# Latent attention: the exchanged query rows written by ScalarE instead of projected by TensorE

**Trace summary.** The page is one execution under the profiler, slowest core; times in us unless marked ns, Lnnn a source line. Parts: engine busy times, 40 slices in busy tenths (PEclk is TensorE's granted clock), DMA queues, the critical chain, the costliest instruction groups (busy, mean ns, idle before and its releaser), DMA issues. The chain is left out here.

```text
span 1539.8 us, 25681 instructions
## 1 busy us (share of the span) xinstructions
PE 1450.3 (94%) x9356; PEld 1289.9 (84%) x9356; DVE 854.8 (56%) x1674; ACT 679.1 (44%) x1921; POOL 638.6 (41%) x523
## 2 busy tenths in 40 slices
PE   4799999999999987999999999998999999879997
PEld 4699999989999986888888888885899999768886
DVE  6734334343346765534443333557776767678885
ACT  4565545445454544322222222235555566534442
POOL 0043421321234540465463737332555555335553
PEclk9899999999999989999999999999999999989998
DMA  6201010010000003323132323510000000000000
GB/s 225 107 1 66 18 56 1 1 46 11 1 1 1 1 1 78 87 62 113 62 112 62 115 64 124 163 45 1 1 1 2 0 1 1 1 0 15 11 14 18
DMA packets 30983, 65.19 MB, mean 42 GB/s; under 512 B 4964, under 2 KB 11428, under 8 KB 29352
## 3 DMA queue, kind: packets, MB, share of 16 engines
q1 hardware_dynamic: 29224, 61.16, 12.5%
q10 hardware_dynamic: 1664, 2.76, 0.6%
HBM read 61.66 MB, written 2.24 MB: 41 GB/s over the span
## 5 line engine op out<-in xcount | busy, mean ns | idle before, releaser
L1255 POOL TENSOR_TENSOR in_lo<-inner,in_hi 128x512 fp32r<-128x512 f32 x100 | 129.4, 1294 | 240.0 <-ACT in_hi L1194 240.0
L1228 DVE TENSOR_TENSOR gated<-m_bank,spread_cw 128x512 f32<-128x512 f32 x100 | 69.1, 691 | 213.7 <-ACT m_bank L1189 210.2
L1189 ACT ACTIVATE m_bank<-m_bank 128x512 f32<-128x512 f32 x100 | 58.1, 582 | 293.9 <-PE m_bank L950 293.9
L721 POOL TENSOR_TENSOR b_prob<-b_prob,b_rec 128x512 f32<-128x512 f32 x64 | 66.7, 1042 | 254.3 <-DVE b_rec L684 254.3
L948 PE MATMUL m_bank<-m_hT_hi,m_hi 128*128 128x512 f32 x400 | 160.3, 401 | 0.6 <-DVE gated L1228 0.6
L949 PE MATMUL m_bank<-m_hT_lo,m_hi 128*128 128x512 f32 x400 | 159.0, 397 | 0.0
L950 PE MATMUL m_bank<-m_hT_hi,m_lo 128*128 128x512 f32 x400 | 158.9, 397 | 0.0
L619 ACT ACTIVATE b_prob<-b_prob,b_nmax 128x128 f32<-128x128 f32 x256 | 99.2, 389 | 79.4 <-DVE b_nmax L678 79.4
L950 PE MATMUL m_bank<-m_hi,in_lo 128*128 128x256 f32 x400 | 112.8, 282 | 0.0
L949 PE MATMUL m_bank<-m_lo,in_hi 128*128 128x256 f32 x400 | 112.2, 281 | 0.0
L948 PE MATMUL m_bank<-m_hi,in_hi 128*128 128x256 f32 x400 | 111.8, 280 | 0.0
(11 more groups left out here) (317 smaller groups left out, 4325.6 us busy)
## 6 DMA issues: line engine op xcount, KB each, us to landing
spread_cw<-cw_rows SPq DMA_DIRECT2D x104, 128.0 KB, 3.0
w_raw<-in_w_attn SPq DMA_DIRECT2D x8, 1024.0 KB, 5.9
m_raw<-in_w_moe SPq DMA_DIRECT2D x20, 384.0 KB, 3.8
spread_cw<-cw_rows SPq DMA_DIRECT2D x16, 224.0 KB, 3.0
fw_raw<-in_w_ffn SPq DMA_DIRECT2D x1, 3072.0 KB, 10.1
spread_cw<-cw_rows SPq DMA_DIRECT2D x16, 192.0 KB, 2.9
spread_cw<-cw_rows SPq DMA_DIRECT2D x16, 160.0 KB, 2.7
X<-in_x SPq DMA_DIRECT2D x4, 512.0 KB, 12.5
```

The source lines that it names most:

```text
L721: pool.tensor_tensor(prob[:, h], prob[:, h], over_groups(rec[:, j % 2, h]), ALU.mult).then_inc(norm_done, 1)
L1189: act.activation(g_ps[i % 2][:], g_ps[i % 2][:], ACT.Silu).then_inc(silu_done, 1)
L1228: ve.tensor_tensor(gated[:, par], g_ps[par][:], spread_cw[:, j], ALU.mult).then_inc(gated_done, 1)
L1255: pool.tensor_tensor(in_lo[:, i % RING], inner[:, i % 2], in_hi[:, i % RING].bitcast(F32), ALU.subtract).then_inc(in_lod, 1)
```

**Starting point.**

| what | value |
| --- | --- |
| time, median of 3 | 1538.14 us (1537.64 to 1538.43) |
| profiled execution: its own time, its span | 1541.6 us, 1539.8 us |
| granted TensorE clock, mean of the span | 0.978 |
| TensorE matmul, busy share of the span | 94% |
| VectorE, ScalarE, GpSimd, busy share | 56%, 44%, 41% |
| the stage's passes | from about 1076 to 1337 us of the span |
| busy in 1200 to 1260 us: PE, DVE, ACT, POOL | 59.95, 43.38, 37.12, 33.60 us |

**Reference program.**

```python
def _rope(x, L):
    half = x.shape[-1] // 2
    ...
    x1, x2 = (x[..., :half], x[..., half:])
    return jnp.concatenate([x1 * cos - x2 * sin, x1 * sin + x2 * cos], axis=-1)
kv_c = kv @ W_kvc
q_c = q @ W_dq
q_nope = (q_c @ W_uq).reshape(b, lq, H, HD).transpose(0, 2, 1, 3)
q_rope = (q_c @ W_qr).reshape(b, lq, H, R).transpose(0, 2, 1, 3)
...
q_rope = _rope(q_rope, lq)
scores = (jnp.einsum('bhqd,bkhd->bhqk', q_nope, k_nope) + jnp.einsum('bhqr,bkr->bhqk', q_rope, k_rope)) * scale
scores = jnp.where(good[:, None, :, :], scores, NEG)
attn = jax.nn.softmax(scores, axis=-1)
out = jnp.einsum('bhqk,bkhd->bqhd', attn, v).reshape(b, lq, H * HD)
return out @ W_o
```

**Patch.** ScalarE copies the query's rotated rows from the projection's PSUM bank to a new SBUF tile `swapped`, with each pair of 32-row quarters exchanged: two copies of 32 partitions by 512 columns for each head, four for each pass. VectorE multiplies that tile by the sine table. `pe_rot` and its weights go, with the load of `qrb` and its split. The order of the work of a pass changes: TensorE projects the first head's query ahead of the first turn and the second head's ahead of the second; ScalarE takes both turns' copies ahead of both groups of exponentials, with the exchanged copies between; VectorE takes both cosine products first and the sine product behind the reciprocals.

```diff
-        b_ps, a_ps, pT_ps, sc_ps, wo_ps = bank[0], bank[1:3], bank[3], bank[4:6], bank[6:8]
-        c_ps = b_ps
+        swapped = sb("swapped", [P, 2, GW])
+        c_ps, a_ps, pT_ps, sc_ps, wo_ps = bank[0], bank[1:3], bank[3], bank[4:6], bank[6:8]
...
-        def pe_rot(pe, it, i):
...
-            parts(pe, b_ps[:], z.wb_hi[:, i], z.wb_lo[:, i], qc_hi[:, columns(it)], qc_lo[:, columns(it)],
-                  start=True, stop=True).then_inc(rot_proj, 1)
...
                 pe_scores(pe, it, i)
+                if ahead:
+                    pe_query(pe, *ahead, 0)
                 if before:
                     pe_turn(pe, *before, 0)
                 if ahead:
-                    pe_rot(pe, *ahead)
-                    pe_query(pe, *ahead, 0)
+                    pe_query(pe, *ahead, 1)
                 if before:
                     pe_turn(pe, *before, 1)
-                if ahead:
-                    pe_query(pe, *ahead, 1)
                 if before:
-                    pe_values(pe, *before, ahead=ahead is not None)
+                    pe_values(pe, *before)
...
+        def act_swap(act, it, i, h):
+            S = it * PAIRS + i
+            act.wait_ge(q_proj, 2 * S + h + 1)
+            if not known_before(it, i, 2):
+                act.wait_ge(rot_done, S - 1)
+            first = KVC if h == 0 else 0
+            for src, dst in ((first, first + HALF), (first + HALF, first)):
+                act.activation(swapped[dst:dst + HALF, i % 2], a_ps[h][src:src + HALF, :], ACT.Copy).then_inc(swap_out, 1)
...
+                if ahead:
+                    act_swap(act, *ahead, 0)
                 if before:
                     act_turn(act, *before, 0)
-                act_exp(act, it, i, 0)
+                if ahead:
+                    act_swap(act, *ahead, 1)
                 if before:
                     act_turn(act, *before, 1)
+                act_exp(act, it, i, 0)
                 act_exp(act, it, i, 1)
                 if before:
                     act_values(act, *before)
...
         def ve_rot(ve, it, i):
-            ve.wait_ge(rot_proj, S + 1)
+            ve.wait_ge(swap_out, 4 * (S + 1))
...
-            ve.tensor_tensor(by_batch(rot[:]), by_batch(b_ps[:]), table(T_SIN_Q), ALU.mult).then_inc(rot_done, 1)
+            ve.tensor_tensor(by_batch(rot[:]), by_batch(swapped[:, i % 2]), table(T_SIN_Q), ALU.mult).then_inc(rot_done, 1)
         def ve_cos(ve, it, i, h):
-            ve.wait_ge(q_proj, 2 * S + h + 1)
+            ve.wait_ge(swap_out, 4 * S + 2 * h + 2)
...
                 if ahead:
-                    ve_rot(ve, *ahead)
                     ve_cos(ve, *ahead, 0)
-                ve_rec(ve, it, i, 0)
-                if ahead:
                     ve_cos(ve, *ahead, 1)
+                ve_rec(ve, it, i, 0)
                 ve_rec(ve, it, i, 1)
+                if ahead:
+                    ve_rot(ve, *ahead)
```

More of the change, by code:

```diff
@@ L1480, in __init__ @@
         self.wa_lo = sb("wa_lo", [QC, HEADS, P], F32R)
-        self.wb_hi = sb("wb_hi", [QC, PAIRS, P], F32R)
-        self.wb_lo = sb("wb_lo", [QC, PAIRS, P], F32R)
+        sb("gap2", [QC, 2 * PAIRS * P])
         self.tab = sb("tab", [P, 6, P])
@@ L1500, in phase_latent_prepare @@
         qr = sb("qr", [QC, HEADS, ROPE])
-        qrb = sb("qrb", [QC, PAIRS, P])
+        sb("gap3", [QC, PAIRS * P])
         wdq_hi, wdq_lo = sb("wdq_hi", [P, KT, QC], F32R), sb("wdq_lo", [P, KT, QC], F32R)
@@ L1653, in _ @@
             def _(sp):
-                for dst, name, arrived in ((qrb, "qrb", rope_in), (qr, "qr", rope_in)):
-                    sp.dma_start(dst[:], ins[name]).then_inc(arrived, 16)
+                sp.dma_start(qr[:], ins["qr"]).then_inc(rope_in, 16)
             @block.gpsimd
@@ L1663, in _ @@
                 pool.memset(z.val[:], 0.0).then_inc(val_zero, 1)
-                pool.wait_ge(rope_hi, 1)
-                pool.tensor_tensor(z.wb_lo[:], qrb[:], z.wb_hi[:].bitcast(F32), ALU.subtract)
                 for odd in range(2):
-                    pool.wait_ge(rope_hi, odd + 2)
+                    pool.wait_ge(rope_hi, odd + 1)
                     high, low, src = rope_parts(odd)
@@ L1700, in _ @@
                         act.activation(out, src, ACT.Copy).then_inc(a_hi, 1)
-                act.wait_ge(rope_in, 32)
-                act.activation(z.wb_hi[:].rearrange("p h c -> p (h c)"), qrb[:].rearrange("p h c -> p (h c)"),
-                               ACT.Copy).then_inc(rope_hi, 1)
                 act_queries(act, 0)
@@ L1714, in _ @@
                         norm_scalar(act, nrm, 3, e.X, True)
+                        act.wait_ge(rope_in, 16)
                         for odd in range(2):
@@ L1766, in phase_latent_attention @@
         bank = [ctx.enter_context(nc.psum_tensor(f"t_bank{i}", [P, GW], F32)) for i in range(8)]
-        b_ps, a_ps, pT_ps, sc_ps, wo_ps = bank[0], bank[1:3], bank[3], bank[4:6], bank[6:8]
-        c_ps = b_ps
-        rot_proj, rot_done, q_proj, cos_done, q_sum = (sem(n) for n in ("rot_proj", "rot_done", "q_proj", "cos_done", "q_sum"))
+        c_ps, a_ps, pT_ps, sc_ps, wo_ps = bank[0], bank[1:3], bank[3], bank[4:6], bank[6:8]
+        rot_done, q_proj, cos_done, q_sum = (sem(n) for n in ("rot_done", "q_proj", "cos_done", "q_sum"))
+        swap_out = sem("swap_out")
         scores_done, masked, max_done, exp_done, rec_done, norm_even, norm_odd = (
@@ L1831, in pe_turn, with pe_values @@
             mm.then_inc(pT_done, 1)
-        def pe_values(pe, it, i, ahead):
+        def pe_values(pe, it, i):
             S = it * PAIRS + i
@@ L1837, in pe_values @@
                 pe.wait_ge(val_in, it + 1)
-            if ahead:
-                pe.wait_ge(rot_done, S + AHEAD + 2)
-            else:
+            if not known_before(it, i, 1):
                 pe.wait_ge(c_lod, S)
@@ L1897, in act_pass @@
             for i in range(PAIRS):
-                before = shifted(it, i, -1, first, last)
+                before, ahead = shifted(it, i, -1, first, last), shifted(it, i, AHEAD, first, last)
+                if ahead:
+                    act_swap(act, *ahead, 0)
                 if before:
                     act_turn(act, *before, 0)
-                act_exp(act, it, i, 0)
+                if ahead:
+                    act_swap(act, *ahead, 1)
                 if before:
                     act_turn(act, *before, 1)
+                act_exp(act, it, i, 0)
                 act_exp(act, it, i, 1)
@@ L1968, in ve_pass @@
                 if ahead:
-                    ve_rot(ve, *ahead)
-                    ve_cos(ve, *ahead, 0)
-                ve_rec(ve, it, i, 0)
-                if ahead:
-                    ve_cos(ve, *ahead, 1)
-                ve_rec(ve, it, i, 1)
+                    ve_cos(ve, *ahead, 0)
+                    ve_cos(ve, *ahead, 1)
+                ve_rec(ve, it, i, 0)
+                ve_rec(ve, it, i, 1)
+                if ahead:
+                    ve_rot(ve, *ahead)
                 if before:
@@ L2033, in _ @@
             def _(act):
+                for i in range(AHEAD):
+                    for h in range(2):
+                        act_swap(act, 0, i, h)
                 act_pass(act, 0, first=True)
@@ L2044, in _ @@
                 for i in range(AHEAD):
-                    ve_rot(ve, 0, i)
                     ve_cos(ve, 0, i, 0)
                     ve_cos(ve, 0, i, 1)
+                    ve_rot(ve, 0, i)
                 ve_pass(ve, 0, first=True)
@@ L2057, in _ @@
                 for i in range(AHEAD):
-                    pe_rot(pe, 0, i)
                     pe_query(pe, 0, i, 0)
@@ L2066, in _ @@
                     pe_turn(pe, GROUPS - 1, PAIRS - 1, h)
-                pe_values(pe, GROUPS - 1, PAIRS - 1, ahead=False)
+                pe_values(pe, GROUPS - 1, PAIRS - 1)
                 pe_out(pe, GROUPS - 1, PAIRS - 2)
@@ L2730, in layouts @@
         "qr": qr,
-        "qrb": np.concatenate([swap(qr[:, 1::2]), swap(qr[:, 0::2])], axis=2),
         "wdq": i["L1_xattn_W_dq"].reshape(KT, P, QC).transpose(1, 0, 2),
```

**Forecast.** TensorE was taken to bound the passes; waiting behind ScalarE's copies, each would lose 0.8 us, 23 us over 29 passes, less about 1 us for the dropped split: near 1560 us. Predicted: 1559 us, range 1542 to 1566.

**Effect.** Slower: a run takes 1.8% more time than it did.

The changed kernel takes 1566.31 us (median of four runs, 1562.97 to 1568.15) against 1538.27 us: 28 us more, a ratio of 1.0177 with a 95% interval of 1.0160 to 1.0193.

What follows compares the result with a forecast made beforehand.

Steps and rivals of the forecast that it cites:

- TensorE bounds the stage before, and ScalarE has room: In the changed passes: TensorE takes 8.04 us from scores to scores with hardly a gap; ScalarE works little over half.
- what the removal is worth: Second projection on TensorE: 0.78 us in each pass, 23 us over 30 passes were nothing else to happen.
- The chain through the copies: From scores through ScalarE's exchanged and turn copies to the output product: pass closes at 8.75 us, 0.8 over the usual 7.95.
- The wait of about 1.5 us in TensorE: TensorE idles 1.5 us in a pass behind ScalarE's copies, twice what it saved.
- Exchanged copies start 0.61 us apart: ScalarE's partial-partition copies: 0.61 us apart, one ending before the next begins; full-width copies overlap at 0.5 us each.
- the 1545 that the prediction gave for overlapping copies: If ScalarE's copies overlap like full-width ones, the pass closes near 8.15 us and the kernel at about 1545 us.
- Four quarter-size copies could be short enough to hide: Chain hides behind TensorE's work: pass 7.2 to 7.4 us, kernel about 1520 us; chance of over 0.2% faster 0.10.
- The sum: Whole kernel: 23 us lost over 29 passes, about 1 us back from the dropped split, near 1560 us.
- The 1 us that the dropped split of the exchanged weights was to give back: Ahead of the stage: dropping the split of the exchanged weights gives about 1 us back.

**Why the kernel got slower, and where the prediction stood.**

**The main cause.** The change makes the kernel 28 us slower because it puts ScalarE's four exchanged copies ahead of the copies of the two turns, and TensorE, which works in program order, waits for those. The turns share one PSUM bank, so the second turn waits for the first one's copy, and the second half of the value sums waits for the second copy. With the same instructions, but each turn and its copy ahead of the exchanged copies, the kernel took 1537.3 us in place of 1566.3: the order alone is 29 us, as much as the whole loss.

**TensorE bounds the stage before, and ScalarE has room: held, but what the removal is worth was overrated.** TensorE was busy 59.95 of 60 us there. The prediction priced the second projection at 0.78 us a pass, 23 us in all were nothing else to happen; its sum does not use this figure. With the projection taken away alone the kernel took 1523.0 us against 1538.6: 15.5 us, and a pass fell by 0.40 us. The other part of the 0.78 us is a wait of 0.34 us that the projection had covered, for ScalarE's copy of the first turn. It was in the trace before the run: a turn's four matmuls, the 0.64 us to its copy and the copy's 0.60 us are longer than the one query projection that was left between the turns.

**The chain through the copies: held.** The prediction followed one pass from scores to query to two exchanged copies, first turn's copy, two exchanged copies, second turn's copy, second half of the sums and output product, and closed it at 8.75 us. The usual pass takes 8.84 us (7.95 before), so the 0.8 us more a pass is 0.89. The wait of about 1.5 us in TensorE is there too: 1.0 us ahead of the second turn (in the pass that starts at 1220.30 us of the changed kernel's trace, the last query matmul starts at 1223.70, the next could start 0.23 later, and the turn starts at 1224.95) and 0.45 ahead of the second half of the sums (1.36 us after the first half in place of 0.9). The steps of a usual pass of 8.84 us came out as follows (L1805 are the scores, L1881 the first two exchanged copies, L1885 the second turn's copy, L1832 the second half of the sums):

```profile
1229.22 1.95 PE L1805 MATMUL t_bank<-l_key,t_q 128*128 x16
...
1231.91 1.20 ACT L1881 ACTIVATE t_swapped<-t_bank 32x512 f32<-32x512 f32 x2 [1.61 <-PE t_bank L950]
...
1234.98 0.60 ACT L1885 ACTIVATE t_pT<-t_bank 128x512 f32<-128x512 f32 x1
...
1235.63 1.16 PE L1832 MATMUL t_bank<-t_pT,t_val 128*128 128x128 f32 x8 [0.23 <-ACT t_pT L1885]
...
1238.06 1.95 PE L1805 MATMUL t_bank<-l_key,t_q 128*128 x16
```

The first exchanged copy starts 2.69 us after the scores, where 2.67 was forecast, and the second turn's copy at 5.76, where it was 5.72. The second half of the sums starts 0.65 us after that copy, where 0.59 was counted: this step is most of the 0.09 us. Two of the prediction's additions are loose: 1.79 and 0.85 give 2.64, not 2.67, and 6.31 and 2.4 give 8.71, not 8.75. Added exactly, the pass would have closed at 8.68 and the time come out 2 us lower, so rounding upwards helped a little.

**Exchanged copies start 0.61 us apart: held, and it decided the size; their width is not the reason.** The prediction took 0.61 us from start to start, from two copies of 64 partitions, against 0.5 us for full-width ones. With four full-width copies from partition 0 in the same places the kernel took 1546.2 us, 20 us less than with the exchanged ones, close to the 1545 that the prediction gave for overlapping copies (its own pass of 8.15 us, 0.2 more than before, would make it 1543; 8.22 was measured). It took the two copies as an example of partial width, but the first of them starts 0.49 us after a full-width one, in the trace of the kernel before (L1591 is the full-width copy, L1594 the first of the two):

```profile
1046.27 0.60 ACT L1591 ACTIVATE k_kvT<-k_bank 128x512 f32<-128x512 f32 x1 [0.63 <-PE k_bank L1570]
1046.76 0.58 ACT L1594 ACTIVATE l_key<-k_bank 64x512 f32<-64x512 f32 x1
```

Both begin at partition 0; only the second of the two, 0.61 us later, begins at partition 64. With one straight copy of 64 partitions for each head, the one from partition 0 also started 0.49 us after the turn's copy. So the spacing comes from the change of the first partition, and that the figure fitted the exchanged copies, which change it at every step, was in part luck. The Trainium skill, in the page "ScalarE: Activation LUTs", section "What ACT_TABLE_LOAD costs", says that ACTIVATEs one after the other overlap by about 93 ns. This case agrees where both begin at the same partition (0.49 us after the start of a copy of 0.60 us) and not where the first partition changes (0.61 to 0.62 us apart).

**Four quarter-size copies could be short enough to hide (about 1520 us): did not happen.** A copy of 32 partitions by 512 columns takes 0.589 us and one of 128 partitions 0.597, while one of 128 partitions by 256 columns takes 0.39: the time goes by the columns.

**The sum: too small by 6 us.** Its terms gave 1560 us, the predicted time was 1559 us with 1566 as the top of its range, and 1566.3 was measured, at that edge. In the traces the stage's scores span 24.9 us more, where 0.8 us in each of 29 passes made 23.2: 1.7 us. The 1 us that the dropped split of the exchanged weights was to give back ahead of the stage did not come: ScalarE ran 1.16 us late before the changed code and 1.15 us late at its last copy ahead of the attention, so that split had lain off the path. The scores began 1.5 us late instead, which makes 2.5 us with the 1 us that was counted; the part behind the stage gave 0.5 back. The lateness is not put down to the change: in the eight profiled executions of this and the other kernels the scores begin anywhere from 1073.1 to 1079.9 us. Some 2 us are left unplaced: the spans of the two profiled executions differ by 25.8 us and the medians by 28.0, and the four runs spread over 5 us.

**What the prediction did not look at** is why the change would not win even with the right order. With the turns and their copies ahead, the kernel is level with the one before (1537.3 against 1538.6 us, ratio 0.9987, interval 0.9968 to 1.0005), though the projection alone is worth 15.5 us. The four copies add about 2.4 us to ScalarE's pass, which comes to 93% busy, and its late exponentials, the reciprocal and GpSimd's normalization close a loop of 7.8 us: TensorE's second turn now waits for that normalization. With VectorE's sine product moved ahead of the reciprocals as well, the normalization was back at 1.04 us in place of 1.53 and the usual pass fell to 7.55 us in the trace, the stage from 242.7 to 238.8 us, but the kernel took 1537.0 us all the same. What takes the rest is not shown. ScalarE's load is one candidate, at 95% busy. Another is the granted clock, whose mean over a run was 0.9735 in the median there, against 0.979 in the kernel before.

**What to carry to other kernels.**

Work that moves to an engine with idle time costs by its place in that engine's order, not by its length alone: before it is put there, follow the results that the bound engine waits for, and put the new work behind them. What a removed instruction is worth is its time less the waits that it covered, which the next releaser's row shows. And an engine's room has to be counted in the new pass: 2.4 us of copies in the 3 us that were idle per pass left little slack for the chain around them.

**What the runs showed of the hardware.**

ScalarE started a copy while the one before was still ending where both began at the same partition: 0.49 us from start to start for copies of 0.60 us, also where the second had 64 partitions and the first 128 (1206.45 and 1206.94, with one straight copy for each head). Where the first partition changed it started 0.61 to 0.62 us later. It is enough that the output's changes: the turn's copy reads and writes from partition 0, the exchanged one behind it reads from 0 and writes from 32, 0.62 us later (1224.30 and 1224.92). For two copies out of PSUM it is enough, too, that the input's changes: the other exchanged copy reads from 32 and writes from 0, and the turn's copy starts 0.61 us after it. An exponential, which reads SBUF, started 0.49 us after that same exchanged copy where it stood behind it, with the turns ahead. An exponential behind the turn's copy starts 0.49 us after it (1226.15 to 1226.64).

GpSimd's 128x512 multiplication took 1.53 us where VectorE's sine product, with both inputs in SBUF, began just ahead of it (1206.22 and 1206.28, with the turns ahead), and 1.04 us once that product stood elsewhere. In the kernel before the same product read PSUM and the multiplication took 1.04 us. The Trainium skill, page "SBUF — State Buffer", section "SBUF: two separate sides", describes a port pair that VectorE and GpSimd share as an exclusive lock, taken also by a VectorE operation with two SBUF inputs; the trace agrees that GpSimd is held up, by 0.49 us of the 0.63 that the product still had to run.
